# Attention heads stored as 16 rows with their sums apart, last projection stores one by one, closing stage in rows of tokens

## The diff under test

The projection's last store of q and k is put ahead of the last store of v, and each of its parts waits for its own columns. In both attention stages the first unit's loads are divided between SyncE and ScalarE, the wait for the constant rows is one for each group of heads, a head is stored as 16 rows, and the four sums of a unit go to a tensor `sums` with a fifth DMA. The combining stage reads the sums with one DMA in place of eight. The closing stage turns the heads and their sums to rows of tokens as they come, takes the reciprocal of 128 x 64 sums in each chunk, multiplies on VectorE, adds x on GpSimd, and turns the normalised rows on TensorE; the float16 parts are made from PSUM by ScalarE (high) and VectorE (low). Its loads are issued by SyncE. Core of the diff:

```diff
     def store_qk(b):
-        sp.wait_ge(qk_lo, 8 * b + 8)
         for m in range(4):
+            sp.wait_ge(qk_lo, 8 * b + 4 + m + 1)
             x, g0 = (qx, kx)[m // 2], 4 * (m % 2)
 ...
+        if c == NC - 1:
+            store_qk(c // 2)
         store_v(c)
-        if c % 2:
+        if c % 2 and c < NC - 1:
             store_qk(c // 2)
 ...
+rows_set, po_set = [sem(f"rows_set{g}") for g in range(HG)], sem("po_set")
 ...
+def load_half(dma, g, b, par):
+    for term, (q_part, k_part) in enumerate(((0, 0), (0, 1), (1, 0))):
+        r = slice(par * 64 + term * DH, par * 64 + (term + 1) * DH)
+        dma.dma_start(qe[g][r, :, :], qx[q_part, 2 * g + par, :, :, bass.ds(b * N, N)]).then_inc(qk_loaded[g], 16)
+        dma.dma_start(ke[g][r, :, :], kx[k_part, 2 * g + par, :, :, bass.ds(b * N, N)]).then_inc(qk_loaded[g], 16)
 ...
-            sp.dma_start(ox[g, h * VW:(h + 1) * VW, bass.ds(b * N, N)],
-                         ost[g % 2][32 * h:32 * h + VW, :, :]).then_inc(o_stored[g % 2], 16)
+            sp.dma_start(ox[4 * g + h, :, bass.ds(b * N, N)],
+                         ost[g % 2][32 * h:32 * h + DH, :, :]).then_inc(o_stored[g % 2], 16)
+        sp.dma_start(sums[b * H + 4 * g:b * H + 4 * g + 4, :], ost[g % 2][DH:P:32, :, :]).then_inc(o_stored[g % 2], 16)
     def start():
-        for g in range(3):
+        load_half(sp, 0, 0, 0)
 ...
+        load_half(act, 0, 0, 1)
         for g in range(HG):
             for par in range(2):
                 r = slice(par * 64 + TK, par * 64 + KS)
                 if const_rows is not None:
 ...
+                    act.dma_start(qe[g][r, :, :], const_rows[0]).then_inc(rows_set[g], 16)
+                    act.dma_start(ke[g][r, :, :], const_rows[1]).then_inc(rows_set[g], 16)
 ...
+            if b == 0:
+                pe.wait_ge(rows_set[g], (1 if const_rows is None else 3) * 2 * 16)
             pe.wait_ge(qk_loaded[g], b * (N_LOAD * 16) + N_LOAD * 16)
 ...
-        pe.wait_ge(rows_set, HG * (1 if const_rows is None else 3) * 2 * 16)
 ...
-for b in range(B):
-    dma.dma_start(self.sums[b * H:(b + 1) * H, :], self.ox[:, DH, b * N:(b + 1) * N]).then_inc(self.loaded, 16)
+dma.dma_start(self.sums[:, :], self.sums_in).then_inc(self.loaded, 16)
 ...
+ps = [ctx.enter_context(nc.psum_tensor(f"{tag}_ps{k}", [P, TC, H], F32)) for k in range(2)]
+pn = [ctx.enter_context(nc.psum_tensor(f"{tag}_pn{e}", [P, CH], F32)) for e in range(EC)]
 ...
-    def turn(c):
-        r = c % XR
-        sp.wait_ge(row_low, c + 1)
-        if c >= XR:
-            sp.wait_ge(y_ready, 2 * (c - XR + 1))
-        for t in range(TC):
-            sp.dma_start_transpose(xt[:, r, :, t * P:(t + 1) * P], xrow[:, c % 2, t, :]).then_inc(turned[r], 16)
+    def load(c):
+        r, tok = c % OR, slice(c * CH, (c + 1) * CH)
+        if c >= OR:
+            sp.wait_ge(att_turned, 2 * (c - OR + 1))
+        sp.dma_start(sums[:, r, :], sums_in[c // 2 * H:(c // 2 + 1) * H, c % 2 * CH:(c % 2 + 1) * CH])\
+          .then_inc(loaded[r], 16)
+        for e in range(EC):
+            sp.dma_start(ot[:, r, e, :], ox[e * 8:(e + 1) * 8, :, tok]).then_inc(loaded[r], 16)
 ...
+    def turn_heads(c):
+        r = c % OR
+        pe.wait_ge(loaded[r], (c // OR + 1) * 3 * 16)
+        if c >= 2:
+            pe.wait_ge(inverted_sums, c - 1)
+        for t in range(TC):
+            last = pe.transpose(ps[c % 2][:, t, :], sums[:, r, t * P:(t + 1) * P], ident[0:H, 0:H])
+        last.then_inc(sums_turned, 1)
         for s in range(2):
             if c:
-                pe.wait_ge(x_added, 2 * (c - 1) + s + 1)
-            for r in range(2):
+                pe.wait_ge(shared, 2 * (c - 1) + s + 1)
+            for n in range(2):
                 for e in range(EC):
-                    last = pe.transpose(pt[s][:, r, e * P:(e + 1) * P],
-                                        att[:, c % 2, e, (2 * s + r) * P:(2 * s + r + 1) * P], ident[:, :])
+                    last = pe.transpose(pt[s][:, n, e * P:(e + 1) * P],
+                                        ot[:, r, e, (2 * s + n) * P:(2 * s + n + 1) * P], ident[:, :])
             last.then_inc(att_turned, 1)
+    def turn_rows(c):
+        pe.wait_ge(normed, TC * (c + 1))
+        for e in range(EC):
+            if c:
+                pe.wait_ge(row_low, EC * (c - 1) + e + 1)
+            for t in range(TC):
+                last = pe.transpose(pn[e][:, t * P:(t + 1) * P], xn[:, c % 2, t, e * P:(e + 1) * P], ident[:, :])
+            last.then_inc(row_turned, 1)
 ...
+    turn_heads(0)
     for c in range(-3, NC):
 ...
         if c == 0:
             pe.wait_ge(prep, 10)
         if c >= 0:
             product(c)
+        if 0 <= c + 1 < NC:
+            turn_rows(c + 1)
+        if c + 4 < NC:
+            turn_heads(c + 4)
+        if c == -3:
+            pe.wait_ge(prep, 4)
+            pe.matmul(psum_abs[:, 0, 0:1], ones[:, :], part[:, :], start=True, stop=True).then_inc(s_sum, 1)
 ...
+    def norm(c):
         k = c % 2
         act.wait_ge(shifted, c + 1)
         if c >= 2:
 ...
+            act.wait_ge(row_turned, EC * (c - 1))
         for t in range(TC):
             act.activation(xn[:, k, t, :], x_res[:, c * TC + t, :], ACT.Identity, bias=shift[:, k, t:t + 1],
                            scale=rstd[:, k, t:t + 1]).then_inc(normed, 1)
 ...
+    def high(c):
+        if c >= 2:
+            act.wait_ge(y_ready, 2 * (c - 1))
         for e in range(EC):
 ...
+            act.wait_ge(row_turned, EC * c + e + 1)
+            act.activation(xh[:, c % 2, e, :], pn[e][:, :], ACT.Copy).then_inc(row_high, 1)
     act.wait_ge(s_eps, 1)
     for c in range(-3, NC):
 ...
         if 0 <= c + 2 < NC:
-            rows(c + 2)
-        if c + 3 < NC:
-            root(c + 3)
+            root(c + 2)
+        if 0 <= c + 1 < NC:
+            high(c + 1)
+        if 0 <= c + 2 < NC:
+            norm(c + 2)
 ...
+    def add_x(c):
+        for s in range(2):
+            pool.wait_ge(shared, 2 * c + s + 1)
+            xs = x_res[:, c * TC + 2 * s:c * TC + 2 * s + 2, :]
+            pool.tensor_tensor(xs, xs, att[:, c % 2, 2 * s:2 * s + 2, :], ALU.add).then_inc(x_added, 1)
     def add_bias(c):
+        pool.wait_ge(normed, TC * (c + 1))
         for t in range(TC):
             pool.tensor_tensor(x_res[:, c * TC + t, :], x_res[:, c * TC + t, :], bias[:, :], ALU.add)\
                 .then_inc(biased, 1)
-    shares.make(pool)
+    add_x(0)
     pool.wait_ge(s_w, 48)
-    for c in range(NC):
-        low(c)
-        add_bias(c)
+    for c in range(-3, NC):
+        if 0 <= c + 1 < NC:
+            add_bias(c + 1)
+        if 1 <= c + 3 < NC:
+            add_x(c + 3)
 ...
     def share(c):
-        dve.wait_ge(loaded[c % OR], (c // OR + 1) * EC * 16)
+        k = c % 2
+        dve.wait_ge(sums_turned, c + 1)
         if c >= 2:
-            dve.wait_ge(att_turned, 2 * (c - 1))
-        for e in range(EC):
-            dve.wait_ge(spread, EC * c + e + 1)
-            dve.tensor_tensor(att[:, c % 2, e, :], ot[:, c % OR, e, :], pb[c % 2][e][:, :], ALU.mult)\
-               .then_inc(shared, 1)
-    def add_x(c):
+            dve.wait_ge(shared, 2 * (c - 1))
+        dve.reciprocal(rec[:, k, :, :], ps[k][:, :, :]).then_inc(inverted_sums, 1)
+        dve.wait_ge(inverted_sums, c + 1)
+        if c >= 2:
+            dve.wait_ge(x_added, 2 * (c - 1))
         for s in range(2):
             dve.wait_ge(att_turned, 2 * c + s + 1)
-            xs = x_res[:, c * TC + 2 * s:c * TC + 2 * s + 2, :]
-            dve.tensor_tensor(xs, xs, pt[s][:, :, :], ALU.add).then_inc(x_added, 1)
+            dve.tensor_tensor(heads(att[:, k, 2 * s:2 * s + 2, :], DH), heads(pt[s][:, :, :], DH),
+                              rec[:, k, 2 * s:2 * s + 2, :].rearrange("p t h -> p (t h)").unsqueeze(2)
+                              .to_broadcast([P, 2 * H, DH]), ALU.mult).then_inc(shared, 1)
 ...
+    def low(c):
+        if c >= 2:
+            dve.wait_ge(y_ready, 2 * (c - 1))
+        for e in range(EC):
+            dve.wait_ge(row_high, EC * c + e + 1)
+            dve.tensor_tensor(xl[:, c % 2, e, :], pn[e][:, :], xh[:, c % 2, e, :], ALU.subtract)\
+               .then_inc(row_low, 1)
 ...
-    shares.invert(dve, 0)
     share(0)
-    shares.invert(dve, 1)
     size_of_weights()
     for c in range(-3, NC):
-        if c + 4 < NC:
-            share(c + 4)
-        if c + 3 < NC:
-            add_x(c + 3)
-            statistics(c + 3)
+        if 1 <= c + 3 < NC:
+            share(c + 3)
+        if 0 <= c + 2 < NC:
+            statistics(c + 2)
         if c >= 0:
             add_y(c)
-        if c + 3 < NC:
-            invert(c + 3)
+        if 0 <= c + 2 < NC:
+            invert(c + 2)
+        if 0 <= c + 1 < NC:
+            low(c + 1)
 ...
-ox = nc.dram_tensor("ox", [HG, 4 * VW, T], F32, kind="Internal").ap()
+ox = nc.dram_tensor("ox", [H, DH, T], F32, kind="Internal").ap()
+sums = nc.dram_tensor("sums", [B * H, N], F32, kind="Internal").ap()
```

(89 more changed lines are left out.)

30 lines of the change are left out of this document (8 added, 22 removed).

## What the kernel has to compute

```
x = x + attention_0(layernorm(x))   # 16 heads of 16, window |i - j| <= 128, output projection Wp, bp
x = x + moe_0(layernorm(x))         # 8 experts, top 2, plus a shared expert
x = x + attention_1(layernorm(x))   # 16 heads of 16, blocks of 64: neighbours, first and last block
x = x + (layernorm(x) @ w_eff.T + bias)   # w_eff: weight cut to -1, 0, 1, times alpha
```

## The kernel as it stood

| what | before |
| --- | --- |
| time, median of 3 runs | 2630.51 us (2626.27 to 2632.43) |
| the profiled execution | 2622.86 us, its span 2621.1 us |
| busy over the span | TensorE 87%, VectorE 71%, ScalarE 64%, GpSimd 41% |
| closing stage: first DMA issue, last DMA issue | 2448.0 us, 2608.5 us |
| closing stage, 2501 to 2558 us | VectorE busy 49.80 of 57 us, TensorE 37.30, ScalarE 23.57, GpSimd 35.45, TensorE's granted clock 0.85 |
| closing stage, 2576 to 2608 us | VectorE busy 15.44 of 32 us, TensorE 17.17, granted clock 0.59 |
| second attention stage: first DMA issue | 1776.0 us; TensorE was idle until about 1792 us, and 25.3 us of its idle time there is put down to the DMA of the constant rows (`a_ke<-mrow`) |
| first attention stage: first load issue, first score matmul | 171.0 us, 181.0 us |
| combining stage: VectorE's wait for the sums | 47.8 us, first issue of their 8 loads at 751.5 us |

### Its profile

How to read it: one execution, slowest core, us unless ns; L and a number is a source line. 1 busy time by engine, 2 the same in 40 slices (tenths; PEclk the granted TensorE clock), 3 DMA queues, 4 the chain that set the end, 5 groups by cost and what they waited for, 6 DMA issues and landing times. The chain is left out here.

```text
span 2621.1 us, 73053 instructions
## 1 busy us (share of the span) xinstructions
PE 2270.3 (87%) x25421; PEld 1349.3 (51%) x25421; DVE 1861.1 (71%) x5617; ACT 1668.9 (64%) x3876; POOL 1073.2 (41%) x1325
## 2 busy tenths in 40 slices
PE   7969999999958588859999995886999999999364
PEld 4633333333326467748888883551444444444143
DVE  4539999999727577734444445756999999995384
ACT  7836888888832555424444445770888888889243
POOL 3523555555549477836666662450000000000164
PEclk9977999999979799979999997995999999999686
DMA  7442333232122566646553435853222222221296
GB/s 236 175 169 66 85 85 85 85 85 85 54 86 69 128 180 185 163 102 140 137 127 93 91 80 169 261 208 103 62 72 77 71 74 72 78 71 36 72 181 154
DMA packets 393760, 298.01 MB, mean 114 GB/s; under 512 B 258593, under 2 KB 326945, under 8 KB 393409
## 3 DMA queue, kind: packets, MB, share of 16 engines
q1 hardware_dynamic: 375904, 249.02, 35.7%
q0 software_dynamic: 12960, 35.60, 3.9%
q10 hardware_dynamic: 4544, 8.72, 1.1%
HBM read 133.53 MB, written 123.69 MB: 98 GB/s over the span
## 5 line engine op out<-in xcount | busy, mean ns | idle before, releaser
L701 ACT ACTIVATE a_pr<-a_pst 128x384 f32<-128x384 f32 (+3 forms) x2176 | 917.0, 484 | 162.4 <-PE a_pst L735 136.3
L649 DVE TENSOR_REDUCE a_mx<-a_psc 128x1 f32<-128x384 f32 (+2 forms) x1152 | 574.2, 565 | 36.6 <-PE a_psc L735 27.4
L735 PE MATMUL a_psc<-a_ke,a_qe 52*128 52x128 f16 (+5 forms) x3072 | 539.6, 287 | 60.6 <-DMA a_ke<-mrow 25.3
L797 PE MATMUL a_po<-a_pr,a_ve 128*17 128x128 f32 (+3 forms) x10496 | 561.8, 302 | 2.0 <-ACT a_pr L701 1.2
L644 DVE CUSTOM_DVE_ANT_0 a_cut<-a_psc,row_mask 128x384 bf16<-128x384 f32 (+1 forms) x1024 | 478.5, 520 | 45.6 <-PE a_psc L735 29.7
L735 PE MATMUL a_pst<-a_qe,a_ke 53*128 53x128 f16 (+5 forms) x3072 | 439.3, 283 | 2.7 <-ACT a_pr L701 0.4
L623 POOL TENSOR_SCALAR_AFFINE_SELECT a_pr<-a_pr 128x512 f32<-128x512 f32 x448 | 275.0, 634 | 300.3 <-ACT a_pr L701 300.3
L735 PEld LDWEIGHTS a_psc<-a_ke,a_qe 52*128 52x128 f16 (+1 forms) x3072 | 223.7, 95 | 224.5 <-DVE a_mx L644 92.0
L735 PEld LDWEIGHTS a_pst<-a_qe,a_ke 53*128 53x128 f16 (+1 forms) x3072 | 153.8, 94 | 319.8 <-ACT a_pr L701 203.9
L797 PEld LDWEIGHTS a_po<-a_pr,a_ve 128*17 128x17 f32 x10496 | 193.7, 96 | 193.8 <-issue 136.6
L856 POOL MEMSET t_spread<- 128x2048 f32 x1 | 1.8, 1804 | 681.8 <-POOLq L464 681.8
(11 more groups left out here) (233 smaller groups left out, 4269.4 us busy)
## 6 DMA issues: line engine op xcount, KB each, us to landing
a_qe<-qx SPq DMA_DIRECT2D x384, 64.0 KB, 2.9
a_ke<-kx SPq DMA_DIRECT2D x384, 64.0 KB, 2.9
vx<-p_vst SPq DMA_DIRECT2D x32, 544.0 KB, 3.3
a_ve<-vx SPq DMA_DIRECT2D x64, 272.0 KB, 3.2
ox<-a_ost SPq DMA_DIRECT2D x256, 68.0 KB
qx<-p_stg SPq DMA_DIRECT2D x64, 256.0 KB, 2.8
kx<-p_stg SPq DMA_DIRECT2D x64, 256.0 KB, 3.1
x_res<-x SPq DMA_DIRECT2D x16, 512.0 KB, 9.1
```

The source lines that it names most:

```text
L649: dve.tensor_reduce(out.unsqueeze(1), psc[(u * n_s + n) % RING][:, 0:width], AXX, ALU.max)\
L701: act.activation(pr[s % SLOTS][:, h // 2, h % 2, 0:width], pst[prob_slot(u, n) % RING][:, 0:width], ACT.Exp, scale=scale).then_inc(p_ready, 1)
L735: last = pe.matmul(out[:, col:col + count], stat, mov(tok, count), start=(k == 0), stop=(k == len(pieces) - 1), skip_group_check=True, til ...
L797: last = pe.matmul(po[h][32 * a:32 * a + VW, tok % CH:tok % CH + w], ve[g][:, t, a * VW:(a + 1) * VW], pr[s % SLOTS][:, a // 2, a % 2, col ...
```

## Forecast, written ahead of the run

The closing stage was taken as bound by VectorE wherever DMA transposes don't hold it up. Terms of 14 + 8 + 6 + 2.5 + 4 = 34.5 us, of which 33 were taken, gave 2597 us, range 2582 to 2613.

## Timing with the edit

Change in run time: -2.7%.

| what | before | after |
| --- | --- | --- |
| time, median of 4 runs | 2629.43 us (2626.27 to 2632.43) | 2559.45 us (2556.15 to 2560.96) |
| ratio, 95% interval | | 0.9734 (0.972 to 0.9747) |
| span of the profiled execution | 2621.1 us | 2554.4 us |
| closing stage, first DMA issue to the end of the span | 2448.0, 173.1 us | 2419.1, 135.3 us |

The kernel is 70.0 us faster; 33 us were forecast, with 2582 us as the low end of the range. The second median for before, 2629.43 us, has one more run in it than the 2630.51 us told above.

A forecast was written before the change was run, and what follows sets the result against it.

The forecast's parts named there:

- a fifth store: In the two attention stages: one more issue on a queue with time to spare, given no gain.
- Chunks every 7.9 us: Closing stage: a chunk every 7.9 us, bound by VectorE, so the stage ends near 2607 us in place of 2621.
- the closing stage's term of 14 us: Closing stage: ends near 2607 us in place of 2621, minus 14 us.
- the 12 us named for the start: Closing stage start: sums' 7.50 us and two reciprocals of 3.36 us no longer ahead of the first multiply, about 12 us.
- 7.3 us by adding groups: Closing stage: VectorE's work in a chunk rises from about 6.7 to 7.3 us, 10 us more over 16 chunks.
- projections: End of each projection: last q and k stores overlap the last subtractions, minus 4 us each.
- the second attention's start: Second attention's first score waits for 12 issues in all, no longer for 24 constant-row issues: minus 6 us.
- the first 2.5 forecast: Start of the first attention: minus 2.5 us.
- the combining stage's start: Combining stage: a single load of the sums, minus 4 us.
- The strongest way to the slower side: Closing stage: TensorE at half clock, 10.9 us a chunk; kernel about 2620 us, or over 2640 if boundaries bring nothing.

## Review

### Why the prediction was wrong

The prediction was 2597 us, range 2582 to 2613, by a sum of terms that came to 34.5 us less; 70.0 us less were measured. The direction was right and the size wrong, for two steps. In the traces the first is off by 18.7 us and the second by 23.8 us.

**"Inside the two attention stages a fifth store is one more issue on a queue that has time to spare, so I give it nothing": missed, and the main cause of the measured gain.** The prediction counted the store's issue and its readers, and not how long the old store of 17 rows took to land. Each attention stage ended in a wait, from the issue of the first of the last unit's four stores to the next stage's first DMA issue, of 13.4 and 13.8 us. For 11 and 12 us of it no engine worked and the DMA engines' busy share was 0.06, one of sixteen. With 16 rows a head and the four sums apart the wait is 4.4 and 4.1 us. With nothing changed in the kernel before but each 17-row store made as 16 rows and one row, it took 2608.78 us, 16.5 us less; with the whole new storing alone, and the sums read back in one DMA, 2593.99 us, 31.3 us less. That is the largest part of the 70 us. The Trainium skill has the rule, in "DMA: Bandwidth & Descriptors", section "Why a DMA increments its semaphore by 16 and not by 1": a DMA is split over the largest number of engines, 16 at most, that divides the slowest dimension of both its access patterns. By that rule 17 rows get one engine and 16 rows all of them; the trace agrees, with 0.06 in the old wait. The prediction could have read it: the gap lies open in the timeline of before.

The middle of the attention stages did not gain: 557.1 and 557.6 us, 642.7 and 643.3 us. There the slow stores landed behind other work. Only the last ones stood on the path.

**"Chunks every 7.9 us": the closing stage's term of 14 us was mis-sized.** The stage shrank by 37.8 us in the trace. That VectorE would bound it was right: it is busy 29.55 of 30 us in the middle, and one more subtraction of 0.68 us in each chunk made the kernel 10.2 us slower. But from the first add of a product to the last, 15 chunks on, the changed kernel took 95.3 us, 6.35 us a chunk, and 100.9 us in a second profile, 6.73 a chunk; at 7.9 it would be 118.5 us. That is 23 us, nearly all of the miss in this stage.

The term doesn't follow from what is given for it, either. At 7.9 us a chunk the adds would take 9.2 us more than the 109.3 us of before, so with the 12 us named for the start the stage would gain 3 us and not 14. The 14 holds only if the first add comes 23 us earlier. It came 22.6 us earlier, so that part came true by more than the prediction gives a reason for, which is luck.

What a chunk costs is read from one without a wait. These are all of VectorE's instructions from one chunk's add to the next in the changed kernel:

```profile
2492.55 1.38 DVE L1947 SCALAR_TENSOR_TENSOR x_res<-t_py,t_alpha_s,x_res 128x512 f32<-128x512 f32 x2
2493.84 0.17 DVE L1929 RECIPROCAL t_rstd<-t_std 128x4 f32<-128x4 f32 x1
2494.04 0.16 DVE L1931 SCALAR_TENSOR_TENSOR t_shift<-t_mv,t_rstd 128x4 f32<-128x4 f32 x1
2494.12 1.29 DVE L1939 TENSOR_TENSOR t_xl<-t_pn,t_xh 128x512 f16<-128x512 f32 x2
2495.33 0.55 DVE L1900 RECIPROCAL t_rec<-t_ps 128x64 f32<-128x64 f32 x1
2495.91 1.29 DVE L1906 TENSOR_TENSOR t_att<-t_pt,t_rec 128x512 f32<-128x512 f32 x2
2497.12 1.40 DVE L1916 BATCH_NORM_STATS2 t_st<-x_res 128x6 f32<-128x256 f32 x4
2498.55 0.38 DVE L1922 BATCH_NORM_AGGREGATE t_mv<-t_st 128x2 f32<-128x6 f32 x4
2498.84 1.38 DVE L1947 SCALAR_TENSOR_TENSOR x_res<-t_py,t_alpha_s,x_res 128x512 f32<-128x512 f32 x2
```

Their lengths add up to 6.62 us, and the next chunk's add starts after 6.29 us, as each length overlaps its neighbour's a little. The prediction had 7.3 us by adding groups and took 7.9, with no reason for the 0.6 us between. In the kernel before, the small `t_shift` took 620 ns at the median, and it takes 0.16 us here; that is most of what is left. In some chunks it takes 1.3 us (last section), and such a chunk lasts 7.44 us. The last chunks are shorter, having no multiply and no statistics beside them.

Inside the stage, three things are told apart. First, 13.1 of the 37.8 us belong to the new storing and its single load of the sums: with the old closing stage put back into the changed kernel, the stage took 160.0 us in place of 173.1. Of these, 7.4 us are at the start (the first multiply comes 17.2 us after the stage begins in the kernel before, and 9.8 with the new storing alone), and 5.9 us between the first and the last add (109.3 and 103.4 us), where the DMA transposes landed in 2.9 us at the median and not in 4.0.

Second, the new closing stage itself is worth 24.6 us: the changed kernel with the old one took 2579.88 us, 45.4 us under the kernel before beside it, where the whole change is 70.0 us under. In the traces 16.0 us of it stand ahead of the first add of a product (27.8 us after the stage begins, 43.8 with the old stage), and 8.1 us between the first add and the last (95.3 and 103.4; 100.9 in the second profile would leave 2.5). The first multiply comes 5.8 us after the stage begins, so 11.4 us earlier than in the kernel before, close to the 12 us forecast. But the forecast put two reciprocals of 3.36 us ahead of the first multiply, and the second starts at 2467.1 us, behind the first multiply at 2465.2. It stood on the way to the first add, as did a fifth multiply and a fourth set of statistics that the new order of chunks puts off. That these make up the rest of the way is argued from the order; no run took them apart.

Third, the DMA transposes: the kernel before without them took 2602.73 us, 22.5 us less, and its adds 83.3 us in place of 109.3. The new stage keeps part of this, at 95.3 us. It has 6.3 us of VectorE work in a chunk where the old one without transposes has 6.1, some chunks lengthened to 7.44, and waits in the last chunks.

**The small terms** were nearer: projections 4 us each forecast, 4.7 found at both; the second attention's start 6 forecast, 4.3 found; the first 2.5 forecast, 0.6 found; the combining stage's start 4 forecast, 1.9 found. Added to the new storing, with the old closing stage in place, projections and starts were worth 14.1 us against a forecast of 16.5. Stages that weren't changed, from the combining stage's last add to the last merge of the second projection, took 4.1 us more; no run looked for the cause.

**The strongest way to the slower side**, TensorE at half clock with 10.9 us a chunk, did not come: its granted clock was 0.83 to 0.95 in the middle of the stage, and TensorE was busy 24.64 of 30 us.

### What to carry to other kernels

At each stage end, look for a stretch in which every engine is idle and the DMA busy share is near one sixteenth: here that was a store whose row count kept it on one DMA engine. Try a number of rows that is a multiple of sixteen, even if the remainder costs a DMA of its own, and mend the last store before a stage boundary first, since here those ahead of it hid behind work. Price a bound engine's loop by the time from one chunk's instruction to the same one of the next, in the steady middle, and price the first and last chunks by themselves; a sum of groups of instructions came out too high here, and an average over the whole loop mixes in the short last chunks.

### What the runs showed of the hardware

**One row more.** Four stores of 17 rows and 68 KB each took from 2434.27 to 2448.04 us with one DMA engine of sixteen busy; eight of 16 rows or one row took 4.4 us from the first issue to the next stage (at the end of the first attention stage). The loads of the heads also changed: with 16 rows to a head lying one behind the other, one was issued in 432 ns at the median, and in 574 ns where each head had 17.

**A tiny VectorE instruction that lasts as long as GpSimd's.** The shift of a chunk (`t_shift`), a scalar_tensor_tensor on 128x4 with both inputs in SBUF, took 164 ns at the median in one profile of the changed kernel and 826 ns in the other (ns min/median/max, first and last start; one line from each):

```profile
L1931 DVE SCALAR_TENSOR_TENSOR t_shift<-t_mv,t_rstd x16: 161/164/1316, 2435.9 to 2533.7; 128x4 f32<-128x4 f32 x16
```

```profile
L1931 DVE SCALAR_TENSOR_TENSOR t_shift<-t_mv,t_rstd x16: 161/826/1323, 2433.6 to 2536.8; 128x4 f32<-128x4 f32 x16
```

The timeline of the second shows what it waits for:

```profile
2472.50 2.50 POOL L1877 TENSOR_TENSOR x_res<-x_res,t_att 128x512 f32<-128x512 f32 x2
...
2473.70 1.32 DVE L1931 SCALAR_TENSOR_TENSOR t_shift<-t_mv,t_rstd 128x4 f32<-128x4 f32 x1
...
2474.95 1.27 DVE L1939 TENSOR_TENSOR t_xl<-t_pn,t_xh 128x512 f16<-128x512 f32 x2
```

GpSimd's two additions end at 2475.00, and the shift that VectorE began at 2473.70 ends at 2475.02. In the first profile GpSimd's pair of additions ran from 2492.85 for 2.51 us, and the shift began at 2494.04, as far into it, and took 0.16 us:

```profile
2492.85 2.51 POOL L1877 TENSOR_TENSOR x_res<-x_res,t_att 128x512 f32<-128x512 f32 x2
```

In both cases the shift begins 1.2 us after the pair, about where the first addition ends and the second begins, and either gets in between them or lasts until the second is done. In the kernel with the extra subtraction the shift comes 1.8 us into the pair, in the middle of the second addition, and takes 0.7 us in most chunks: one that began at 2457.49 ended at 2458.20, and the pair at 2458.18.

A chunk without the delay lasts 6.3 us and one with it 7.44 us; there are two such among the full chunks of the first profile and seven in the second, so 5 x 1.14 = 5.7 us of difference. The shift's whole group took 12.1 us of busy time in the second profile and 6.6 us in the first, 5.5 us more, and the adds took 100.9 and 95.3 us. The Trainium skill, "GPSIMD Engine Reference", section "Specifications", says that GpSimd shares its SBUF interfaces with VectorE, with contention where a VectorE instruction has two SBUF inputs; the shift is the one of the chunk's instructions that has, and the trace agrees. No run took the overlap away, so the price of it rests on these profiles.
